# Two transformer layers on eight cores: query masks and shift copies on ScalarE, row maxima over two banks, the first residuals in PSUM, the softmax scale in the exponential, and a new order of work

## Chip, cores and metric

One Trainium2 chip, all 8 cores. Each core does two of the 16 sequences of the batch and never talks to another core. The time is device microseconds (us) of the slowest core, so one late core sets it.

## What is computed

Every sequence has 128 tokens of 128 features (f32). Two decoder layers follow each other, each with self-attention, cross-attention to a context of 128 tokens, and a mixture of experts. Cut to what matters:

```
# layer 0: post-norm, biases, no mask.       layer 1: pre-norm (rmsnorm), no bias, masked.
for st in (self, cross):                     # 4 attention stages in all: st = 0, 1 | 2, 3
    q, k, v = x@wq+bq, kv@wk+bk, kv@wv+bv    # 16 heads of 8 features
    p = softmax(q @ k.T / sqrt(8))           # 128 x 128 for each head
    x = layernorm(x + (p @ v) @ wo + bo)     # layer 1: x = x + ..., rmsnorm ahead of the stage
# mixture of experts: 8 experts (layer 1: 8 and a shared one), hidden width 512, the two best gates
x = x + sum_e gate[e] * (act(x @ w1[e] + b1[e]) @ w2[e] + b2[e])   # relu | silu
```

A key that the mask blocks gets the score -65504, as in the reference, and is treated apart from the others in stages 2 and 3.

## The kernel before

**Tiling.** The tokens of one sequence fill the 128 partitions or the 128 columns of a tile, so one core has two independent streams of work, b = 0 and b = 1. Each stream has four PSUM banks of 512 f32 columns: SC[0] and SC[1] (scores, hidden layers), OB and TB (everything else).

**Order.** The order of all work is one list, `ORDER` (from line 91), of pieces `name.b.numbers`. Every engine walks the whole list and issues the pieces that are its own. So each engine does its pieces strictly in the order of the list, and a piece whose inputs are late holds up all later pieces of its engine. The weights and masks come by DMAs from SyncE's queue (lines 317 to 335) in a fixed order that waits for no computation: stage 0's weights, inputs, stage 1's weights, the eight experts of layer 0, the masks (line 330), the rest.

**One attention stage**, by its pieces (`st` is the stage):
- `kproj`, `qproj`, `kh`, `ab`, `ka`, `kc`, `kb`, `va` (TensorE; ScalarE; VectorE; GpSimd): project keys, values and queries. To score 4 heads with one matmul the keys are spread to a tile A (4 copies, each with all but one group of 8 rows zeroed, lines 765 and 1048), and the queries to a tile QA of two copies j = 0, 1, each with half of the 32-row quarters zeroed.
- `qh` (ScalarE, line 646 or 650): writes the rounded, scaled queries QH. `qa` (VectorE, line 780): two multiplications of QH by a mask column give QA. `qf` (ScalarE): unrounded queries QF. `ql` (GpSimd, lines 1056 and 1060): QF - QH gives what rounding lost, and two masked multiplications put it in QB.
- `s1` g = 0..3 (TensorE, line 409): scores with the queries in the partitions, one bank each (SC[0], SC[1], OB, and SC[0] again). `mx` g (VectorE, line 786): the row maxima of one bank, 4 of them from 512 columns. `nm` a = 0, 1 (line 794 or 798): minus the maxima of one half of the heads. `nt` (TensorE, line 433): transposes them. `sc` (ScalarE, line 657) and `sd` (VectorE, line 810): copy the two parts of that into QB, so that the shift is a row of the next matmul.
- `s2` u = 0..3 (TensorE, lines 465 to 470): scores with the keys in the partitions, less the maxima. `ex` (ScalarE, line 666): exponential. `av` (TensorE, line 481): times the values. `ot0`, `ot1`: copies to SBUF. `tk` (TensorE, line 493): four transposes, after both copies.
- `nr` (VectorE, lines 832 to 840): divides by the sums. `hb`, `at`, `op` (TensorE, ScalarE, TensorE): transpose back, copy, output projection.
- `rs` (VectorE, line 874): adds the residual to the projection, then the moments (lines 853 to 857) or the squares (lines 846 and 849). `pw` (GpSimd, line 1087): power -1/2. `yn`, `fm`, `ns`: normalise (line 862 or 903), transpose, scale to the next stage's input XT. `af` (GpSimd): the token-major copy X.

In stages 0 and 1 TensorE also multiplies zeros (`keep_clock`, line 348) 3 times ahead of `s1`, 2 ahead of `s2` and 3 ahead of `fm`.

**Masks.** `masks.0` is one VectorE piece. It waits for the DMA of the masks and makes MZ, MA and MF from them (lines 910 to 926), which are first used in stage 2. In the list before it comes in the first expert's work of layer 0, behind all of stage 1's maxima:

```python
def blocked_keys():
    dve.wait_ge(m_in, 16)            # the masks' DMA, line 330
```

**Experts.** `h` (line 530), `hr`/`hs` (activation), `y` (line 550), `ad` (line 988), with `lg`, `rank`, `gates` for the gates. `j1`, `j2` are the norm between the layers. When the last expert of a sequence is added, SyncE sends it out: first it waits for b = 0, then for b = 1 (line 339).

Of the kernel before, what the change touches and what calls it, by code (L numbers as in the profile page):

```python
# [29 lines left out]
F32 = mybir.dt.float32  # L30
# [15 lines left out]
HALF = D // 2  # L46
# [11 lines left out]
V_BIAS = len(COLS) + 8  # L58
N_COL = V_BIAS + 2
LO, CM, QM = N_COL, N_COL + 1, N_COL + 1 + CS  # L60
SM = QM + JS
N_COLS = SM + CS
# [12 lines left out]
LN_STEPS = (3, 3, 6, 2, 2)  # L75
# [27 lines left out]
mx.0.1.3 s2.0.1.0 yn.1.0 ex.0.1.0 nm.0.1.1 af.1.0 ab.1.1 fm.1.0 nt.0.1.1 s2.0.1.1 ns.1.0 va.1.1
sc.0.1.1 sd.0.1.1 qproj.1.1 kc.1.1 ex.0.1.1 s2.0.1.2 qh.1.1 s2.0.1.3 ex.0.1.2 qa.1.1 av.0.1.0
av.0.1.1 ex.0.1.3 kb.1.1 av.0.1.2 ot0.0.1 qf.1.1 s1.1.1.0 av.0.1.3 mx.1.1.0 s1.1.1.1 ot1.0.1
s1.1.1.2 ql.1.1 mx.1.1.1 tk.0.1 nm.1.1.0 s1.1.1.3 nr.0.1 nt.1.1.0 sd.1.1.0 sc.1.1.0 hb.0.1
mx.1.1.2 s2.1.1.0 at.0.1 mx.1.1.3 op.0.1 ex.1.1.0 nm.1.1.1 rs.0.1 s2.1.1.1 av.1.1.0 ex.1.1.1
nt.1.1.1 sd.1.1.1 pw.0.1 sc.1.1.1 av.1.1.1 yn.0.1 ot0.1.1 af.0.1 fm.0.1 s2.1.1.2 ns.0.1 s2.1.1.3
# [1080 lines left out]
```

## Time and profile before

| | us |
|---|---|
| median of 3 runs | 161.18 (160.95 to 161.38) |
| the profiled execution, its time | 160.65 |
| the same execution, span of its slowest core (6) | 158.9 |
| its other cores' spans | 155.9 to 158.0 |
| TensorE busy on core 6 | 145.9 (92%) |
| VectorE, ScalarE, GpSimd busy | 104.5, 76.4, 48.6 |

The time of an execution is some 1.75 us above the span of its slowest core. A time in a row is counted from the start of the span of that row's core. A duration with "x8" beside it is that of eight instructions drawn together, and such stretches of a matmul overlap their neighbours by its latency.

### The profile page before, as it was taken

Reading aid. Unit: us, or ns where it says so; the run is one execution under the profiler, and the core shown is the slowest. Engines: PE = TensorE matmul, PEld = TensorE weight load, DVE = VectorE, ACT = ScalarE, POOL = GpSimd, SP = SyncE. Lnnn points to the kernel's source line nnn. Section 1 sums busy time; section 2 is a strip of 40 time slices with the busy share of each in tenths; the row PEclk is TensorE's granted clock in tenths of the full one; section 3 lists DMA queues with packets and bytes.
Section 4 is the critical chain, followed back from the end, with each engine's and each line's share of the span. In section 5 each row is a group of like instructions: output and inputs, shape, how many; then the busy total and the mean of one; then the engine's idle time right before and its main releaser. Section 6 shows DMA issues by size and latency. Waiting matters only on the chain.

```text
span 158.9 us, 3414 instructions; the slowest of 8 cores (155.9 to 158.9 us)
## 1 busy us (share of the span) xinstructions
PE 145.9 (92%) x1218; PEld 120.0 (76%) x1218; DVE 104.5 (66%) x320; ACT 76.4 (48%) x209; POOL 48.6 (31%) x94
## 2 busy tenths in 40 slices
PE   6997799979999999999999939999689999999993
PEld 1954566646578999999997717696458899999993
DVE  0459785695957542663776798684897764757563
ACT  3644356548355665648537503637408334424330
POOL 4575706839230030110902189201750010000000
PEclk9999999999999999999999995999999999999999
DMA  5999999899950000000000000000000000000001
GB/s 141 166 232 268 248 333 239 288 322 308 319 192 5 0 0 0 4 0 0 4 2 0 0 2 4 0 0 4 0 0 0 6 0 0 0 4 0 0 4 33
DMA packets 7088, 12.42 MB, mean 78 GB/s; under 512 B 920, under 2 KB 2080, under 8 KB 7072
## 3 DMA queue, kind: packets, MB, share of 16 engines
q1 hardware_dynamic: 6784, 12.13, 27.1%
q8 instruction: 10, 0.16, 0.4%
q10 hardware_dynamic: 288, 0.08, 0.2%
q14 instruction: 6, 0.05, 0.1%
HBM read 12.07 MB, written 0.13 MB: 77 GB/s over the span
## 4 chain that ended last, share of the span: by engine, by line
PE 79%; DVE 12%; issue 3%; DMA 2%; ACT 1%
PE SC L530 20%; PE TB L550 10%; PE OB L550 9%; DVE MX L786 6%; PE SC L468 5%; PE SC L470 4%; PE OB L481 3%; PE TB L378 3%; PE SC L409 3%; PE SC L465 3%; PE SC L363 2%; DMA XF<-x_feat 2%; PE TB L493 2%; PE TB L348 2%; PE SC L348 2%
## 5 line engine op out<-in xcount | busy, mean ns | idle before, releaser
L1087 POOL TENSOR_TENSOR RD<-RE,EXPN 128x1 f32<-128x1 f32 x12 | 6.6, 550 | 61.3 <-DVE RE L857 34.9
L666 ACT ACTIVATE PT<-SC 128x512 f32<-128x512 f32 x32 | 18.7, 597 | 12.8 <-PE SC L470 12.3
L702 ACT ACTIVATE HT<-SC,CV 128x128 f32<-128x128 f32 x64 | 18.1, 368 | 10.7 <-PE SC L530 7.2
L468 PE MATMUL SC<-QA,A 128*128 128x256 f32 x64 | 21.1, 354 | 2.2 <-ACT QB L657 1.0
L786 DVE TENSOR_REDUCE MX<-SC 128x4 f32<-128x512 f32 x24 | 16.1, 686 | 4.1 <-PE SC L409 3.7
L530 PE MATMUL SC<-XT,W1b 128*128 128x128 f32 x144 | 18.2, 276 | 0.1
L530 PEld LDWEIGHTS SC<-XT,W1b 128*128 128x128 f32 x144 | 17.1, 192 | 0.5 <-issue 0.5
L707 ACT ACTIVATE HT<-SC 128x512 f32<-128x512 f32 x18 | 10.5, 597 | 14.3 <-PE TB L550 7.2
L971 DVE SCALAR_TENSOR_TENSOR HT<-HT,SC 128x512 f32<-128x512 f32 x18 | 12.2, 684 | 7.7 <-ACT HT L707 7.5
L530 PE MATMUL SC<-XT,W1a 128*128 128x128 f32 x128 | 16.9, 278 | 0.0
L470 PE MATMUL SC<-QB,KB 128*128 128x256 f32 x64 | 16.6, 283 | 0.0
L468 PEld LDWEIGHTS SC<-QA,A 128*128 128x128 f32 x64 | 12.5, 195 | 4.5 <-issue 2.0
L530 PEld LDWEIGHTS SC<-XT,W1a 128*128 128x128 f32 x128 | 15.4, 192 | 0.6 <-issue 0.2
L1048 POOL TENSOR_SCALAR A<-AB,CV 128x256 fp32r<-128x256 f32 x24 | 11.7, 502 | 10.9 <-DVE AB L753 10.0
L470 PEld LDWEIGHTS SC<-QB,KB 128*128 128x128 f32 x64 | 12.4, 193 | 0.5
L409 PE MATMUL SC<-A,QA 128*128 128x512 f32 x24 | 12.1, 539 | 0.7 <-DVE MX L786 0.3
L780 DVE TENSOR_SCALAR QA<-QH,CV 128x256 fp32r<-128x256 f32 x16 | 9.3, 619 | 3.4 <-ACT QH L646 3.0
L550 PE MATMUL TB<-W2b,HT 128*128 128x128 f32 x80 | 10.6, 277 | 0.0
L550 PEld LDWEIGHTS TB<-W2b,HT 128*128 128x128 f32 x80 | 9.6, 192 | 0.2 <-issue 0.2
L683 ACT ACTIVATE XT<-OB,CV 128x128 f32<-128x128 f32 x10 | 4.0, 405 | 11.3 <-PE OB L511 11.2
L657 ACT ACTIVATE QB<-TB 32x128 fp32r<-32x128 f32 x16 | 4.3, 268 | 10.0 <-PE TB L433 9.5
L988 DVE SCALAR_TENSOR_TENSOR X<-OB,G,X 128x128 f32<-128x128 f32 x16 | 5.5, 349 | 5.4 <-PE OB L550 4.8
(149 smaller groups left out, 300.8 us busy)
## 6 DMA issues: line engine op xcount, KB each, us to landing
W1b<-w SPq DMA_DIRECT2D x9, 256.0 KB, 6.9
W2b<-w SPq DMA_DIRECT2D x9, 256.0 KB, 9.6
W1a<-w SPq DMA_DIRECT2D x8, 256.0 KB, 7.9
W2a<-w SPq DMA_DIRECT2D x8, 256.0 KB, 9.2
WA<-att_w SPq DMA_DIRECT2D x3, 384.0 KB, 10.7
RV<-rows SPq DMA_DIRECT2D x1, 548.0 KB, 8.7
MI<-masks SPq DMA_DIRECT2D x1, 512.0 KB, 10.6
WA<-att_w SPq DMA_DIRECT2D x2, 192.0 KB, 3.3
```

The source lines that it names most:

```text
L409: pe.matmul(o[:], QA[b][:, a, j, :], A[b][:, a], start=st < 2, stop=True, skip_group_check=True).then_inc(s1[b], 1)
L468: pe.matmul(half, A[b][:, a, 2 * c2 + cc, :], QA[b][:, a], start=st < 2, stop=False, skip_group_check=True)
L470: i = pe.matmul(half, KB[b][:, a, 2 * c2 + cc, :], QB[b][:, a], start=False, stop=True, skip_group_check=True)
L530: i = pe.matmul(SC[x % 2][b][:, c * S:(c + 1) * S], W1[l][:, e, c * 128:(c + 1) * 128], XT[(1, 4)[l]][b][:], start=True, stop=True)
L550: i = pe.matmul(y_bank(b, x), HT[x % 2][b][:, c, :], W2[l][:, e, c, :], start=c == 0, stop=c == HC - 1, skip_group_check=True)
L666: act.activation(PT[b][:, u, :], s2_bank(b, u)[:], ACT.Exp).then_inc(ex[b], 1)
L702: i = act.activation(HT[x % 2][b][:, c, :], SC[x % 2][b][:, c * S:(c + 1) * S], ACT.Relu, bias=B1[:, e, c:c + 1])
L707: act.activation(HT[x % 2][b][:].rearrange("p c t -> p (c t)"), SC[x % 2][b][:], ACT.Tanh, scale=0.5).then_inc(th[b], 1)
L780: i = dve.tensor_scalar(QA[b][:, :, j, :], QH[b][:], col(QM + j), None, ALU.mult)
L786: dve.tensor_reduce(MX[b][:, a, j, :], s1_bank(b, g)[:].rearrange("p (c k) -> p c k", c=CS), AX.X, ALU.max).then_inc(mx[b], 1)
L971: dve.scalar_tensor_tensor(HT[x % 2][b][:].rearrange("p c t -> p (c t)"), HT[x % 2][b][:].rearrange("p c t -> p (c t)"), 1.0, SC[x % 2][b] ...
L1048: i = pool.tensor_scalar(A[b][:, :, c, :], AB[b][:], col(CM + c), 1.0, ALU.mult, ALU.mult)
```

## The change

Five things, and the list `ORDER` is replaced as a whole.

1. **Queries.** QH, QL and the piece `qa` go. ScalarE writes the masked queries QA itself: `scale` is the mask column, `bias` a masked bias, with 4 activations of 128x128 in stages 0 and 1 (2 before) and 2 of 128x256 in stages 2 and 3 (1 before). QF is made in the same way, on 64 partitions, and GpSimd's `ql` is one subtraction of 64x512.
2. **Scale.** The factor 1/sqrt(8) moves from the queries to the exponentials (`scale=SCALE`); constants added to shifts are divided by it.
3. **Maxima.** One `mx` takes two neighbouring banks, 1024 columns, so there are 2 for each stage; both halves' `s1` must be there, and `s1` g = 3 waits for the first `mx`.
4. **Copies, sums.** `sd` moves from VectorE to ScalarE. `tk` is split into `tk0` (after `ot0`) and `tk1`. In stages 0 and 1 a new TensorE piece `ri` puts X into the PSUM bank of the output projection, which adds to it; line 874 goes there, and the moments and `yn` read PSUM. An extra column in X carries the epsilon, so line 849 goes. The norm between the layers has one vector pass fewer and one that runs beside `pw`.
5. **Order.** Stage 0 of b = 0 and b = 1 now runs side by side. `keep_clock` becomes pieces `w0` to `w3`, the same number. `masks.0` stands ahead of `mx.0.1.0`, the first maxima of stage 1. The last `ad` is now b = 0's.

```diff
-            def queries(b, st, dst, done):
+            def queries(b, st, dst, rows, done):
...
-                    for h in range(2):
-                        i = act.activation(dst[:, h, :], TB[b][:, h * S:(h + 1) * S],
-                                           ACT.Identity, scale=SCALE,
-                                           bias=CB[:, 4 * st + 2 + h:4 * st + 3 + h])
+                    for a, j in ((0, 0), (0, 1), (1, 0), (1, 1)):
+                        n = query_bias(st, JS * a + j)
+                        i = act.activation(dst[0:rows, a, j, :], TB[b][0:rows, a * S:(a + 1) * S],
+                                           ACT.Identity, scale=CV[0:rows, QM + j:QM + j + 1],
+                                           bias=CV[0:rows, n:n + 1])
...
-            def row_max(b, st, g):
-                a, j = divmod(g, JS)
-                dve.wait_ge(s1[b], 4 * st + g + 1)
-                dve.tensor_reduce(MX[b][:, a, j, :], s1_bank(b, g)[:].rearrange("p (c k) -> p c k", c=CS),
+            def row_max(b, st, a):
+                dve.wait_ge(s1[b], 4 * st + 2 * a + 2)
+                src = P[b][:, 512 * (1 - a):512 * (3 - a)]
+                dve.tensor_reduce(MX[b][:, a, :], src.rearrange("p (h k) -> p h k", h=JS * CS),
                                   AX.X, ALU.max).then_inc(mx[b], 1)
...
-                act.activation(PT[b][:, u, :], s2_bank(b, u)[:], ACT.Exp).then_inc(ex[b], 1)
+                act.activation(PT[b][:, u, :], s2_bank(b, u)[:], ACT.Exp,
+                               scale=SCALE).then_inc(ex[b], 1)
...
+            def residual_in(b, st):
+
+                pe.wait_ge(ot0[b], st + 1)
...
+                pe.matmul(OB[b][:, D:2 * D], ID, X[b][:], start=True, stop=False,
+                          skip_group_check=True)
...
-                for j in range(JS):
-                    i = pool.tensor_scalar(QB[b][0:HALF, :, j, :], QL[b][:],
-                                           CV[0:HALF, QM + j:QM + j + 1], 1.0, ALU.mult, ALU.mult)
-                i.then_inc(ql[b], 1)
+                pool.tensor_tensor(QB[b][0:HALF], QF[b][:], QA[b][0:HALF].bitcast(F32),
+                                   ALU.subtract).then_inc(ql[b], 1)
```

The part of the new list on which the prediction turns, from b = 0's entry to stage 1 on, the lines around `masks.0` whole:

```diff
-qf.0.1 kb.0.1 qa.0.1 nr.1.0 s1.0.1.0 s1.0.1.1 ql.0.1 mx.0.1.0 s1.0.1.2 hb.1.0 kproj.1.1 at.1.0
...
-y.0.0.0 gates.0.0 masks.0 gt.0.0 tk.1.1 gc.0.0 hr.0.0.1 b2.0.0 h.0.0.2 h.0.0.3 ad.0.0.0 hr.0.0.2
...
+qproj.0.1 kc.1.1 w3.1.0 qh.0.1 s1.0.1.0 qf.0.1 pw.1.0 s1.0.1.1 kb.1.1 masks.0 s1.0.1.2 ql.0.1
+mx.0.1.0 yn.1.0 s1.0.1.3 nm.0.1.0 fm.1.0 af.1.0 mx.0.1.1 nt.0.1.0 ns.1.0 w2.0.1 sc.0.1.0
+qproj.1.1 sd.0.1.0 nm.0.1.1 s2.0.1.0 qh.1.1 nt.0.1.1 s2.0.1.1 sd.0.1.1 s1.1.1.0 ex.0.1.0 s1.1.1.1
...
+af.0.1 ns.0.1 hb.1.1 lg.0.0 at.1.1 h.0.0.0 rank.0.0 op.1.1 h.0.0.1 hr.0.0.0 rs.1.1 w3.1.1 le.0.0
...
+hr.1.1.8 y.0.1.7 hs.1.1.8 ad.1.1.7 y.1.1.8 ad.0.1.7 y.0.1.8 ad.1.1.8 ad.0.1.8
```

No DMA is changed but that of the constants, which has a few more columns, and no place in a DMA queue.

## Rows read from the trace of the kernel before

**Rows 1.** Spans and mean granted clock of four of the cores.
```profile
core 0: 158.0 us, clock 0.968
core 1: 157.6 us, clock 1.000
core 6: 158.9 us, clock 0.989
core 7: 155.9 us, clock 1.000
```

**Rows 2.** Busy time by stretch on core 6: columns PE, PEld, DVE, ACT, POOL, then PEclk.
```profile
55.00:60.00 5.00, 5.00 (x48) 5.00 (x46) 1.89 (x8) 3.52 (x13) 1.47 (x3) 1.00 0.00 0
...
88.00:96.00 8.00, 5.52 (x33) 3.88 (x33) 6.70 (x22) 2.75 (x8) 4.67 (x8) 0.96 0.00 1
96.00:100.00 4.00, 3.98 (x19) 3.31 (x19) 3.28 (x7) 1.78 (x5) 3.81 (x7) 0.66 0.02 4
...
112.00:118.00 6.00, 4.12 (x20) 2.07 (x19) 5.35 (x14) 1.37 (x5) 4.77 (x9) 1.00 0.00 0
```

**Rows 3.** Core 7: issue and landing of the masks' DMA.
```profile
L330 SPq DMA_DIRECT2D MI<-masks x1: 1054/1054/1054, 22.4 to 22.4; - x1
...
DMA to landing us min/median/max: 11.7/11.7/11.7
```

**Rows 4.** Core 6: the same DMA.
```profile
L330 SPq DMA_DIRECT2D MI<-masks x1: 768/768/768, 21.0 to 21.0; - x1
...
DMA to landing us min/median/max: 10.6/10.6/10.6
```

**Rows 5.** Timeline of core 6, VectorE: first and last of the masks' seven instructions.
```profile
50.26 0.49 DVE L910 TENSOR_SCALAR MZ<-MI 128x256 f32<-128x256 int32 x2
...
52.44 0.17 DVE L926 TENSOR_TENSOR MF<-MF 128x4 f32<-128x4 f32 x1
```

**Rows 6.** Timelines of core 7: stage 1's first maxima, layer 0's first expert.
```profile
28.36 1.29 DVE L786 TENSOR_REDUCE MX<-SC 128x4 f32<-128x512 f32 x2
...
44.82 1.14 PE L530 MATMUL SC<-XT,W1a 128*128 128x128 f32 x8
```

**Rows 7.** Timelines of core 6: the same two, then b = 1's last pieces of stage 1.
```profile
30.74 1.29 DVE L786 TENSOR_REDUCE MX<-SC 128x4 f32<-128x512 f32 x2
...
47.19 1.14 PE L530 MATMUL SC<-XT,W1a 128*128 128x128 f32 x8
48.25 0.62 PE L481 MATMUL SC<-PT,VA 128*9 128x128 f32 x16
...
50.80 0.60 PE L493 MATMUL TB<-CV,OT 128*128 128x128 f32 x4
```

**Rows 8.** Groups by line and shape, core 6: busy us, mean ns, idle before.
```profile
L786 DVE TENSOR_REDUCE MX<-SC 128x4 f32<-128x512 f32 x24 | 16.1, 686 | 4.1 <-PE SC L409 3.7
L918 DVE TENSOR_REDUCE MF<-MA 128x2 f32<-128x256 bf16 x2 | 0.7, 416 | 0.0
L780 DVE TENSOR_SCALAR QA<-QH,CV 128x256 fp32r<-128x256 f32 x16 | 9.3, 619 | 3.4 <-ACT QH L646 3.0 <-ACT QH L650 0.3
L646 ACT ACTIVATE QH<-TB,CB 128x128 fp32r<-128x128 f32 x8 | 2.5, 370 | 0.6 <-PE TB L378 0.6
L1056 POOL TENSOR_TENSOR QL<-QF,QH 64x256 f32<-64x256 f32 x8 | 5.9, 735 | 0.8 <-ACT QF L646 0.8
L1060 POOL TENSOR_SCALAR QB<-QL,CV 64x256 fp32r<-64x256 f32 x16 | 7.7, 488 | 0.8
L657 ACT ACTIVATE QB<-TB 32x128 fp32r<-32x128 f32 x16 | 4.3, 268 | 10.0 <-PE TB L433 9.5
L874 DVE TENSOR_TENSOR RR<-OB,X 128x128 f32<-128x128 f32 x4 | 1.2, 290 | 1.0 <-PE OB L502 0.9
```

**Rows 9.** TensorE's wait ahead of stage 2 of b = 1, core 6.
```profile
PE SC L408 <- DVE VA L775: 1.3, 1, 1.3
```

**Rows 10.** SyncE's timeline at the end, core 6: the two output DMAs' issue.
```profile
156.18 1.03 SPq L339 DMA_DIRECT2D out<-X  x2
```

More of the change, by code:

```diff
@@ L57 @@
 AW = 6 * D
[L58 to L62, printed above, removed]
+K_BIAS, KL_BIAS, Q_BIAS = len(COLS), len(COLS) + 4, len(COLS) + 8
+V_BIAS = Q_BIAS + 4 * JS
+LO = V_BIAS + 2
+CM = LO + 1
+SM = CM + CS
+QM = SM + CS
+N_COLS = QM + JS
 C_ID, C_GW, C_B1 = N_COLS, N_COLS + D, N_COLS + D + 2 * NE
@@ L74 @@
 AFTER = (0, 1, 3, 4)
-LN_STEPS = (3, 3, 6, 2, 2)
+LN_STEPS = (2, 2, 4, 1, 1)
 def norm_base(i):
@@ L103 @@
[L103 to L108, printed above, removed]
@@ L196, in two_layers @@
         BEF = RV[:, R_BEF:].rearrange("p (i j) -> p i j", i=NE)
-        X = each("X", [128, D])
+        XE = each("X", [128, D + 1])
+        X = [t[:, 0:D] for t in XE]
         XT = [each(f"XT{i}", [128, S]) for i in range(5)]
@@ L243, in two_layers, with banks @@
         GTT = each("GTT", [NE, S])
[L247 to L252 removed]
+        P = [ctx.enter_context(nc.psum_tensor(f"P_{b}", [128, 4 * 512], F32)) for b in range(NB)]
+        def banks(i):
+            return [P[b][:, 512 * i:512 * (i + 1)] for b in range(NB)]
+        OB, SC, TB = banks(0), [banks(1), banks(2)], banks(3)
         x_in, c_in, m_in, t_in, wq_in = sig("x_in"), *map(sem, ("c_in", "m_in", "t_in", "wq_in"))
@@ L344, in _, with keep_clock @@
         def _(pe):
-            def keep_clock(bank, n):
+            def keep_clock(b, k, st=0):
+                if k == 0:
+                    bank = OB[b]
+                elif k == 1:
+                    pe.wait_ge(ab[b], st + 1)
+                    bank = SC[0][b]
+                elif k == 2:
+                    pe.wait_ge(mx[b], 2 * st + 1)
+                    bank = SC[1][b]
+                else:
+                    pe.wait_ge(an[b], st + 1)
+                    bank = TB[b]
+                n = (4, 3, 2, 3)[k]
                 for _ in range(n):
@@ L611, in _ @@
             act.wait_ge(cols_in, 16)
-            act.wait_ge(c_act, 1)
-            for a in range(2):
-                act.activation(CB[:, 4 * a:4 * a + 2], col(key_bias(a, 0), 2), ACT.Copy,
-                               scale=col(LO)).then_inc(c_act, 1)
-                act.activation(CB[:, 4 * a + 2:4 * a + 4], col(query_bias(a, 0), 2), ACT.Copy,
-                               scale=SCALE).then_inc(c_act, 1)
-            act.wait_ge(c_act, 5)
             def mask_identity():
@@ L1137, with by_quarter @@
     twice = lambda v: np.concatenate([v[..., h * HALF:(h + 1) * HALF] for h in (0, 0, 1, 1)], -1)
+    p = np.arange(128)
+    def by_quarter(v):
+        v = v.reshape(-1, 2, 1, 128)
+        keep = (p // 32 % JS == np.arange(JS)[:, None])[None, None]
+        return np.where(keep, v, np.float32(0)).reshape(len(v), -1)
     stages = []
@@ L1147 @@
     by_half = lambda v: list(twice(v).reshape(2, 128))
-    p = np.arange(128)
     picks = [p >= HALF] + [p % 32 // HD == i for i in range(CS)] + \
-        [p // 32 % JS == j for j in range(JS)] + [p % 32 == i for i in range(CS)]
+        [p % 32 == i for i in range(CS)] + [p // 32 % JS == j for j in range(JS)]
     in_cols = [p0(v) for v in COLS[:4]] + [p1(v) for v in COLS[4:]]
-    for s in ("sa", "ca"):
-        in_cols += by_half(p0(f"{s}_bk")) + by_half(p0(f"{s}_bq"))
+    k_cols = [v for s in ("sa", "ca") for v in by_half(p0(f"{s}_bk"))]
+    in_cols += k_cols + [np.where(p >= HALF, v, np.float32(0)) for v in k_cols]
+    in_cols += [v for s in ("sa", "ca") for v in by_quarter(twice(p0(f"{s}_bq"))).reshape(-1, 128)]
     in_cols += [p0(f"{s}_bv")[in_r] for s in ("sa", "ca")]
```

264 lines of the change are left out of this document (124 added, 140 removed).

## The prediction

> **What bounds the kernel now.** I read the spans of the cores first [rows 1]. The time is that of the slowest core, and the cores lie 3 us apart, so what a change does has to be followed on more than one of them. Then the busy time by stretch [rows 2]: inside the experts TensorE has no gap (5.00 of 5.00 us), and there only fewer matmuls would help; the change removes none. The gaps are where attention stands alone: 2.5 us of 8 idle at 88 to 96, then 1.9 of 6 at 112 to 118, with VectorE nearly always busy there (6.70 and 5.35 us) and the granted clock down to 0.66 at 96 to 100. The rest is stages 0 and 1, ahead of the first expert. That expert starts at 44.82 on core 7 and at 47.19 on core 6; the first maxima of stage 1 start at 28.36 and 30.74 [rows 6, 7]. Both cores need the same 16.45 us between the two, so this stretch is a fixed chain, and a core's lead or lag is made before it.
>
> Last I read when the masks arrive. Their DMA is issued at 22.4 on core 7 and lands 11.7 us later, at **34.1**; on core 6 it is 21.0 + 10.6 = **31.6** [rows 3, 4]. Nobody waits for it now: its first reader starts at 50.26 [rows 5].
>
> **The change, part by part.**
>
> *The masks' new place.* In the new list VectorE meets `masks.0` ahead of `mx.0.1.0`. SyncE's queue waits for no computation and its order is unchanged, so the landing stays where it is. VectorE stands until 34.1 on core 7, does the masks' seven instructions in 2.35 us (50.26 to 52.61) [rows 5], and starts stage 1's first maxima at 36.45. Before it was 28.36 [rows 6]: **+8.1 us** on core 7. On core 6 it is 31.6 + 2.35 = 33.95 against 30.74 [rows 7]: +3.2. What is queued behind the waiting piece: `mx.0.1.0`, then `yn.1.0`, and so b = 1's whole way to stage 1 too. TensorE can issue only `s1.0.1.0` to `s1.0.1.2` and then stands at `s1.0.1.3`, which needs the first maxima. Neither stream can cover for the other. The 2.35 us that leave their old place lay beside dense matmuls and are worth nothing there.
>
> *From those maxima to the first expert.* I walked the new list from `mx.0.1.0` with durations of the trace. One `mx` takes 1024 columns: between two copies of the 512 row, 1.37, and one, 0.69; the step from 416 ns at 256 columns to 686 at 512 [rows 8] extends to 1.23, which I take. Two of those replace four of 0.69, so VectorE saves 0.3 us a stage, and the second half's maxima come 0.2 to 0.5 later, because `s1` g = 3 now waits for 1.23 instead of 0.69. The queries: `qa` goes (two of 0.62 [rows 8], with a handoff), against two more ScalarE activations ahead of `s1`, +0.5 to +0.74 (370 ns each, overlapped by a third), and two more behind them in `qf`. GpSimd's `ql` goes from 0.74 + 2 x 0.49 to one subtraction of twice the columns, between 0.74 and 1.5: no later than before, and the maxima stand ahead of its reader. `sd` joins `sc` on ScalarE, 268 ns [rows 8] in series instead of a queue on VectorE: at worst +0.27 for each half, at best -0.3; I take nothing. The residual pass, 290 ns [rows 8], leaves the tail for a matmul that is hidden before it. The split of `tk` saves some 0.2 at the tail. In the walk ScalarE is what holds this stretch, since b = 1's `qh` and `qf` stand among b = 0's four exponentials; the first expert comes 16.05 us after the maxima, **-0.4** against 16.45. Lowest bound: 16.45 less `qa`, the residual and the tail split, 14.5; highest: 16.45 plus four more activations of 0.37, 17.9.
>
> *What is left over.* When the first expert starts now, b = 1 still has half of its products with the values and its four transposes to do (0.62 and 0.60 [rows 7]), in between experts. In the new order these are done. TensorE is dense from there on, so this counts in full: **-1.1** with the overlap taken off.
>
> *The clock.* TensorE stands for several microseconds at the masks' wait on core 7. Before the stretch at 0.66 it had stood 2.5 of 8 us [rows 2], so I expect the lower of its two levels (1.2 GHz against 2.4) behind the wait. What that costs I take from cores 0 and 1: granted clock 0.968 and 1.000, spans 158.0 and 157.6 [rows 1]: **+0.4**. The Trainium skill's "TensorE: Matmul & The Clock Gate", section "Terms", charges the throttled time times the lost share; on core 0 that would be 0.032 x 158 = 5 us, and the spans do not agree. By that rule an estimated 4 us at half rate would cost 2.0 and the sum would be 165.6.
>
> *Stages 2 and 3.* TensorE's wait for `va` ahead of stage 2 of b = 1 (1.3 us [rows 9]) is not cured: with `qa` gone, the list puts b = 0's output path of stage 2 (`hb`, `op`) ahead of `s1.1.2.0`, and `nr.0.2` stands behind both streams' `va` and `ab` on VectorE. I get `s1` there 0.4 later than now. In stage 3 of b = 1, `qa` stood alone between `qh` and `s1`, and 2.0 are won, but `mx.1.3.0` (1.23) is now ahead of `yn.0.4`, so that the first expert of layer 1 comes only 1.0 earlier. Bounds: nothing, and all the idle time of the two gaps, 4.4 [rows 2]. The walk says **-1.0**. The norm between the layers is shorter by some 0.6 us of VectorE, beside dense experts: nothing.
>
> *The start.* Side by side, stage 0 of b = 0 is 1 us slower and that of b = 1 some 3 to 5 faster. On all cores this ends ahead of the masks' landing, and the wait takes it. So it is zero in the sum. Likewise the scale in the exponential: an operand of an instruction that is there anyway.
>
> *The end.* The last `ad` is now b = 0's, and SyncE issues b = 0's output first. Now the first issue is over when the last `ad` comes; then both follow it. Two issues take 1.03 us together [rows 10]: between 0.3 and 0.5 more, **+0.4**.
>
> **Sum, on core 7:** 155.9 + 8.1 - 0.4 - 1.1 + 0.4 - 1.0 + 0.4 = 162.3. On core 6: 158.9 + 3.2 - 0.4 - 1.1 - 1.0 + 0.4 = 160.0, with the clock's 0.4 already in its trace. So the slowest core becomes the one whose masks land last, not the one that is slowest now. The profiled execution took 160.65 for a span of 158.9, 1.75 more, so 162.3 + 1.75 = **164.0**. The median of the runs shown, 161.18, is 0.5 above the profiled one. I do not add that: other cores were late there, and here the landing decides.
>
> **The rivals.**
>
> *The wait is covered (faster).* If `masks.0` is reached only when the masks are there, because stage 0 of both streams takes longer than I think, or they land earlier, the 2.35 us fill a gap that VectorE has while the queries are made. My walk of stage 0 brings core 6 to the maxima at 31.85, 1.1 later than now. Then 158.9 + 1.1 - 0.4 - 1.1 - 1.0 + 0.4 = 157.9, or 159.6 as a time. The same comes out with the wait if the gaps of stages 2 and 3 close nearly whole (-4.4 instead of -1.0 gives 160.6). For it: VectorE loses 1.24 + 0.3 + 0.6 us of work in every stage, and it is the busiest engine in the gaps [rows 2]. Against: the landing is read from two cores, 34.1 and 31.6, and core 7 was at its maxima at 28.36. The point that decides is a landing later than some 29.5 us on the core in question. Chance 0.25.
>
> *It comes out even.* Wait and gains cancel: a latest landing of 32 instead of 34.1 and 1.5 more won in stages 2 and 3 give 162.3 - 2.1 - 1.5 + 1.75 = 160.5 to 161.5. Chance 0.09.
>
> *ScalarE becomes the bound (slower still).* It gets 4 more activations in each of stages 0 and 1 of each stream, 16 x 0.37 = 5.9 us, plus 16 copies of 0.27 in all stages. If these stand ahead of the exponentials in every stage, the 16.05 become 17.9 and each later stage loses 0.3: 164.0 + 1.9 + 0.6 = 166.5. Against: ScalarE is busy for only 2.75 of 8 and 1.37 of 6 us in the gaps [rows 2]. Chance 0.11.
>
> **How the numbers follow.** The forecast has chance 0.55; its own range is 162.0 to 166.0: the landing's place by 1 us, the chain from 14.5 to 17.9, stages 2 and 3 from 0 to -3, which do not all fall on one side. A measurement of this kernel can tell about 0.3% from no change, 160.7 to 161.7. Faster takes the first rival and no part of the forecast: 0.25. Same: 0.09. Slower: 0.55 + 0.11 = 0.66. The range for 8 in 10 leaves out half of the faster case below and the tail of the slowest above: 159.6 to 166.2.
>
> **What the changed profile would show.** VectorE's MZ (line of `blocked_keys`) is released by the DMA of the masks, with some 2 to 6 us of idle time before it, at 30 to 34 us; the first `mx` of stage 1 follows 2.35 us behind the landing on every core, and the slowest core is one with a late landing. TensorE is idle ahead of the fourth `s1` of stage 1. From that `mx` to the first expert it is about 16 us. One `mx` takes 1.2 us. The first `h` of layer 1 comes about 1 us sooner, counted from the first `h` of layer 0, plus the 1.1 of what is left over. The prediction is wrong if the MZ instruction shows no wait for the DMA, if the masks land before 30 us on all cores, or if the idle time ahead of stages 2 and 3 of b = 1 is gone.

## The result and the profile after

| | before | after |
|---|---|---|
| median, us | 161.12 | **173.64** (172.95 to 174.55) |
| ratio, 95% interval | 1 | 1.078 (1.073 to 1.083) |
| spans of the cores, us | 155.9 to 158.9 | 166.6 to 172.7 |
| forecast, range | | 164.0, 159.6 to 166.2 |

The kernel before was run again beside the changed one, hence 161.12 and not 161.18. The change costs 7.8%. The sign was forecast, the size was not: 2.8 us were expected, 12.5 came. Some executions are disturbed, with part of the cores slower at a lower clock: ratios and times below are of undisturbed ones, and the profiles of e2 and k1, which are of disturbed ones, are not read.

The spans of four cores after, as in [rows 1]:

```profile
core 3: 172.7 us, clock 0.960
...
core 5: 166.6 us, clock 0.980
core 6: 169.8 us, clock 0.960
core 7: 168.3 us, clock 0.990
```

Every core is slower than the slowest of before. The masks' DMA on core 3, the slowest, against [rows 3, 4]:

```profile
L331 SPq DMA_DIRECT2D MI<-masks x1: 1017/1017/1017, 23.1 to 23.1; - x1
...
DMA to landing us min/median/max: 10.6/10.6/10.6
```

It lands at 33.7. The timeline of VectorE on core 3 around it: the masks' instructions of [rows 5], then the maxima of [rows 6].

```profile
30.98 0.15 DVE L862 TENSOR_SCALAR RE<-MV 128x1 f32<-128x1 f32 x1
33.77 1.08 DVE L912 TENSOR_SCALAR MZ<-MI 128x256 f32<-128x256 int32 x2 [2.63 <-DMA MI<-masks]
34.77 1.75 DVE L913 TENSOR_SCALAR MA<-MI 128x1024 bf16<-128x1024 int32 x1
36.55 0.75 DVE L920 TENSOR_REDUCE MF<-MA 128x2 f32<-128x256 bf16 x2
...
37.69 1.22 DVE L798 TENSOR_REDUCE MX<-P 128x8 f32<-128x1024 f32 x1
```

The wait of the forecast is there: 2.63 us idle, ended by the DMA. But the masks then take 3.9 us (33.77 to 37.69) and not 2.35. MA took 0.69 at its old place and takes 1.75 here. GpSimd on the same core, at the same time:

```profile
33.46 1.04 POOL L1062 TENSOR_SCALAR KB<-A 64x1024 fp32r<-64x1024 f32 x1
34.56 1.41 POOL L1054 TENSOR_TENSOR QB<-QF,QA 64x512 fp32r<-64x512 f32 x1
```

TensorE's waits on core 3, and the stretches by busy time (columns as in [rows 2]):

```profile
PE P L414 <- DVE MX L798: 6.2, 3, 4.9
PE P L413 <- DVE MX L798: 3.1, 2, 1.8
PE P L511 <- DVE AN L847: 1.2, 2, 1.1
```

```profile
30.00:35.00 5.00, 3.06 (x16) 1.72 (x15) 2.02 (x7) 3.35 (x9) 4.87 (x10) 1.00 0.98 298
35.00:40.00 5.00, 1.03 (x4) 0.85 (x5) 4.41 (x10) 0.00 (x0) 1.58 (x3) 0.74 0.99 308
40.00:45.00 5.00, 5.00 (x27) 3.86 (x26) 1.60 (x3) 3.97 (x11) 0.29 (x1) 0.58 1.02 333
...
100.00:105.00 5.00, 3.10 (x12) 1.41 (x12) 4.64 (x9) 0.85 (x4) 4.76 (x7) 1.00 0.01 2
105.00:110.00 5.00, 4.52 (x20) 3.50 (x21) 2.13 (x5) 3.78 (x12) 1.67 (x2) 0.66 0.00 0
...
125.00:130.00 5.00, 2.76 (x14) 1.70 (x14) 4.29 (x8) 1.28 (x5) 1.82 (x2) 0.95 0.00 0
130.00:135.00 5.00, 5.00 (x36) 4.49 (x36) 1.35 (x5) 2.56 (x6) 0.00 (x0) 0.70 0.00 0
```

The waits for the maxima were 0.5 us in all before (core 6); now they are 9.3. On this core each stretch in which TensorE has stood (1.03 busy of 5, 3.10, 2.76) is followed by one in which it is busy for 4.52 to 5.00 of 5 us at a granted clock of 0.58 to 0.70 (its lower level is 0.5). Core 7 has stood too (2.75 of 5 at 100 to 105, and again at 120 to 125), and shows 1.00 behind it:

```profile
105.00:110.00 5.00, 4.94 (x36) 3.54 (x37) 2.36 (x8) 3.82 (x10) 1.28 (x1) 1.00 0.00 0
...
130.00:135.00 5.00, 5.00 (x51) 4.22 (x49) 3.02 (x15) 2.60 (x5) 0.00 (x0) 1.00 0.01 3
```

The groups of core 3 that answer to [rows 8]:

```profile
L798 DVE TENSOR_REDUCE MX<-P 128x8 f32<-128x1024 f32 x16 | 19.4, 1221 | 10.2 <-PE P L414 10.1
...
L653 ACT ACTIVATE QA<-P,CV 128x128 fp32r<-128x128 f32 x16 | 5.9, 465 | 2.3 <-PE P L390 2.3
L653 ACT ACTIVATE QF<-P,CV 64x128 f32<-64x128 f32 x16 | 5.9, 468 | 0.0
...
L1054 POOL TENSOR_TENSOR QB<-QF,QA 64x512 fp32r<-64x512 f32 x8 | 10.3, 1284 | 13.8 <-ACT QF L653 6.9 <-ACT QF L658 6.9
```

The reduction of 1024 columns takes 1221 ns, as estimated (1.23), and the subtraction lies between its bounds. One QA takes 465 ns, not the 370 of QH that were taken for it: `scale` is now a column too. The masks' instructions, too, were dearer than taken. More than the prices, what did not hold is where the pieces stand.

To see where the time came from I cut each run in four on every core: the start to stage 1's first maxima (M), from M to layer 0's first expert, from there to layer 1's first expert, and from there to the end. Medians over the eight cores, from the timelines. With wide maxima M stands behind two score matmuls instead of one, some 0.2 us later. The runs e1 to h2 are described below.

| run | M | M to first expert | to layer 1's | to the end | ratio |
|---|---|---|---|---|---|
| before | 29.1 | 16.45 | 70.6 | 41.0 | 1 |
| after | 36.0 | 18.9 | 71.7 | 43.2 | 1.078 |
| e1, masks back | 33.2 | 19.3 | 71.7 | 43.2 | 1.060 |
| e9, one bank | 34.7 | 18.8 | 72.8 | 43.2 | 1.077 |
| e5, both | 32.3 | 18.1 | 73.1 | 41.7 | 1.055 |
| e8, e1 and clock kept | 32.9 | 19.3 | 71.7 | 41.6 | 1.051 |
| e6, e5 in the old order | 30.8 | 17.2 | 72.3 | 41.4 | 1.026 |
| e11, e6, copies back | 30.7 | 17.2 | 71.6 | 40.9 | 1.016 |
| e10, e6, queries back | 28.2 | 16.1 | 71.3 | 41.3 | 1.000 |
| e12, e6, both back | 29.4 | 16.2 | 71.1 | 40.9 | 0.999 |
| e4, two banks alone | 32.3 | 17.6 | 72.6 | 40.9 | 1.031 |
| e3, the change in the old order | 32.2 | 17.5 | 72.6 | 42.3 | 1.041 |
| e13, e12 in the new order | 35.5 | 18.6 | 73.2 | 41.8 | 1.078 |
| h1, old start, new rest | 31.5 | 20.7 | 72.7 | 43.2 | 1.061 |
| h2, new start, old rest | 33.2 | 19.0 | 72.0 | 41.3 | 1.042 |

### The profile page after: what moved, and what is told of

It is laid out like the page before. It is cut to its first block, busy times and chain, and to the rows that moved or that the text cites. A ratio compares the mean times of both kernels' runs of the same rounds, so it can differ in the third digit from the quotient of the medians.

```text
span 172.7 us, 3389 instructions; the slowest of 8 cores (166.6 to 172.7 us)
## 1 busy us (share of the span) xinstructions
PE 151.8 (88%) x1226; PEld 123.6 (72%) x1226; DVE 92.0 (53%) x260; ACT 91.4 (53%) x245; POOL 45.1 (26%) x80
## 4 chain that ended last, share of the span: by engine, by line
PE 66%; SPq 12%; DVE 9%; DMA 6%; ACT 2%; issue 2%; POOL 1%
PE P L540 19%; PE P L560 18%; DMA MI<-masks 6%; SPq L329 6%; PE P L469 4%; SPq L330 4%; PE P L482 4%; PE P L471 4%; PE P L414 3%; PE P L466 3%; PE P L390 2%; DVE MX L798 2%; PE P L413 2%; DVE SQ L853 1%; PE P L496 1%
## 5 line engine op out<-in xcount | busy, mean ns | idle before, releaser
L681 ACT ACTIVATE PT<-P 128x512 f32<-128x512 f32 x32 | 19.0, 598 | 12.2 <-PE P L471 11.7
L798 DVE TENSOR_REDUCE MX<-P 128x8 f32<-128x1024 f32 x16 | 19.4, 1221 | 10.2 <-PE P L414 10.1
L718 ACT ACTIVATE HT<-P,CV 128x128 f32<-128x128 f32 x64 | 18.2, 371 | 9.9 <-PE P L560 6.2
L469 PE MATMUL P<-QA,A 128*128 128x256 f32 x64 | 22.4, 371 | 0.5 <-ACT QB L676 0.3
L723 ACT ACTIVATE HT<-P 128x512 f32<-128x512 f32 x18 | 10.8, 598 | 17.6 <-PE P L540 16.7
L540 PE MATMUL P<-XT,W1b 128*128 128x128 f32 x144 | 19.7, 285 | 0.4 <-ACT XT L699 0.4
L540 PEld LDWEIGHTS P<-XT,W1b 128*128 128x128 f32 x144 | 18.2, 201 | 0.9 <-issue 0.9
L560 PE MATMUL P<-W2b,HT 128*128 128x128 f32 x144 | 18.5, 276 | 0.0
L471 PE MATMUL P<-QB,KB 128*128 128x256 f32 x64 | 17.7, 297 | 0.0
L560 PEld LDWEIGHTS P<-W2b,HT 128*128 128x128 f32 x144 | 17.2, 192 | 0.2 <-issue 0.2
L540 PE MATMUL P<-XT,W1a 128*128 128x128 f32 x128 | 17.3, 278 | 0.0
```

The lines of the kernel that those rows point to most:

```text
L469: pe.matmul(half, A[b][:, a, 2 * c2 + cc, :], QA[b][:, a], start=st < 2, stop=False, skip_group_check=True)
L471: i = pe.matmul(half, KB[b][:, a, 2 * c2 + cc, :], QB[b][:, a], start=False, stop=True, skip_group_check=True)
L540: i = pe.matmul(SC[x % 2][b][:, c * S:(c + 1) * S], W1[l][:, e, c * 128:(c + 1) * 128], XT[(1, 4)[l]][b][:], start=True, stop=True)
L560: i = pe.matmul(y_bank(b, x), HT[x % 2][b][:, c, :], W2[l][:, e, c, :], start=c == 0, stop=c == HC - 1, skip_group_check=True)
L681: act.activation(PT[b][:, u, :], s2_bank(b, u)[:], ACT.Exp, scale=SCALE).then_inc(ex[b], 1)
L718: i = act.activation(HT[x % 2][b][:, c, :], SC[x % 2][b][:, c * S:(c + 1) * S], ACT.Relu, bias=B1[:, e, c:c + 1])
```

## The experiments

Fifteen kernels ran. Ratios are to the kernel before, run beside them on the same chip. Not all runs were on one chip, so where two runs are compared the difference of their ratios times 161 us is the better figure.

**1. The masks.** In e1 `masks.0` goes back into the first expert's work; in e2 it alone is moved in the kernel before.

```diff
-qf.0.1 pw.1.0 s1.0.1.1 kb.1.1 masks.0 s1.0.1.2 ql.0.1
+qf.0.1 pw.1.0 s1.0.1.1 kb.1.1 s1.0.1.2 ql.0.1
```

> The kernel after, with the one piece masks.0 moved out of stage 1, behind xb.0.0 in the first experts. Theory M (the masks' wait is most of the loss): the wait and the masks' 3.9 us on VectorE go, the first maxima of stage 1 come right behind their scores (34.1 instead of 37.7 on core 3), and the time falls by 3 to 4 us, to about 170. If M were the whole cause it would be 163 or less. Theory O (the new order itself is worse in every later stage too): at least 7 us above the kernel before stay, 168 or more, with the same 18.9 us from the first maxima to the first expert, and the same 43 us from layer 1's first expert to the end.

> The kernel before, with only masks.0 moved ahead of mx.0.1.0. Theory M: the landing (30 to 34 us) plus 2.4 to 3.9 us of masks sets the first maxima, 4 to 8 us later than now, and the time becomes 165 to 168. Rival (the streams cover for each other): b = 1 goes on in stage 0 meanwhile, and the time rises by less than 2 us, to under 163.

Measured: e1 170.6 us, 1.060 (1.053 to 1.066); e2 167.8 us, 1.042 (1.032 to 1.052). Alone the piece costs 6.7 us, between the 3.2 and the 8.1 that were forecast for it on cores 6 and 7. Inside the change it is worth 3.0, because the start is late there anyway: without the masks, M is at 33.2 in the new order, 29.1 before. So the wait explains a quarter of the loss.

**2. The maxima.** e4 is the kernel before with reductions of two banks. e3 has all edits with the old list, e6 is e3 with one-bank reductions. e9 and e5 are the change and e1 with one-bank reductions. The edit of e5, e6 and e9 (that of e4 is its reverse, on the kernel before):

```diff
-                dve.wait_ge(s1[b], 4 * st + 2 * a + 2)
-                src = P[b][:, 512 * (1 - a):512 * (3 - a)]
-                dve.tensor_reduce(MX[b][:, a, :], src.rearrange("p (h k) -> p h k", h=JS * CS),
+                dve.wait_ge(s1[b], 4 * st + g + 1)
+                dve.tensor_reduce(MX[b][:, a, CS * j:CS * j + CS],
+                                  s1_bank(b, g)[:].rearrange("p (c k) -> p c k", c=CS),
```

> The kernel before with the two-bank maxima alone. Theory E: the fourth s1 of each stage waits 0.5 us longer, seen as PE waits for MX in all eight stages; 162 to 164. Rival: VectorE saves 0.3 us in each stage and nothing waits longer; 160 to 161.3.

> All edits of the change but the order: the old list, with two-bank maxima at the place of the second one of each pair, the residual matmul and both halves of the transposes at the old place of tk, the clock keepers where they were. Theory O: the edits by themselves are worth a little, 157 to 161.5, since VectorE loses 12 us of work. Theory E (the edits cost: ScalarE's four activations, the wait of the fourth s1 for a 1.22 us reduction): 163 to 168.

> The changed kernel with two things undone: the masks' piece in the first expert, and maxima of one bank each (four reductions of 512 columns in place of two of 1024, at the place where the pair stood in the list; the fourth score matmul waits for the first of them alone). Against the run with only the masks moved back (170.6 us, ratio 1.060). Theory: the two-bank maxima are the largest remaining cost, as they were in the kernel before (4.8 us), so this comes to 165 to 166.5 us, the first expert starts at 49 to 51, and the waits for the maxima fall below 0.5 us each. Rival: the new order is what costs, and the two-bank maxima are hidden in it by the other stream; then it stays at 169 us or more.

> The changed kernel with only the maxima undone: one bank each, the masks in their new place. Theory that the costs add: the two-bank maxima are worth about 5 us in the new order as in the old one, and the masks' wait keeps its 3, so 168 to 169.5 us against 173.6. Rival: the masks' wait hides the maxima of stage 1, and the walk in stages 0, 2 and 3 has slack: 172 us or more.

Measured: e4 166.0 us, 1.031 (1.023 to 1.038); e3 167.7, 1.041; e5 169.6, 1.055 (1.047 to 1.064); e9 173.1, 1.077 (1.070 to 1.084). e4 and e3 confirm the theory that the wide reduction costs, and e4 is above its range of 162 to 164. e5 and e9 give the rival. In the order of before, the wide reduction costs 4.8 us by itself, where the walk had only the second half's maxima 0.2 to 0.5 later. (e4 also lays the four banks side by side; so does e12, which stands level with the kernel before, so the layout is not what costs.) TensorE's waits in e4, core 1, which before had 0.5 us for the maxima in all:

```profile
PE P L406 <- DVE MX L783: 2.7, 4, 1.1
...
PE P L405 <- DVE MX L783: 0.8, 1, 0.8
```

Score matmul 4 needs the bank of matmul 1. With one bank it waits for a reduction that can run beside matmuls 2 and 3; with two it waits until 2 is there and then for 1.22 us. But what it costs depends on the order: 4.8 us alone, 2.4 between e6 and e3, and between e5 and e1 (1.055, 1.060) and e9 and the change (1.077, 1.078) no more than the intervals allow for. My theory that the costs add fell with e9. By the table, the wide reduction in the new order (e5 to e1) loses 0.9 before M, 1.2 behind it and 1.5 at the end, and gives 1.4 back in the middle. All but the 0.9 is mostly where TensorE's clock falls (experiment 5): on the cores that show 1.00 in a stretch it takes 18.1 and 18.3 us behind M, 71.6 and 71.7 in the middle, and 41.7 at the end in both kernels. So the wide reduction by itself is not what makes the change slow.

**3. The work moved to ScalarE.** e6, with the old list and one-bank reductions, still has all other edits.

> All edits but the two-bank maxima, in the order of before, with the masks where they were. The same kernel with two-bank maxima took 167.7 us (ratio 1.041). Theory: the maxima are nearly all of that, and masked queries on ScalarE, shift copies on ScalarE, residuals in PSUM and the scale in the exponential come to nothing together: 160 to 162.5 us. Rival: the work moved to ScalarE, and GpSimd's subtraction of 512 columns beside VectorE's instructions (1.28 us where I had 0.74 as the lower bound), cost by themselves: 164 us or more, with waits of TensorE for the queries and for the normalised tokens above those of before.

Measured: 165.2 us, 1.026 (1.019 to 1.034): the rival, not my theory. Three kernels undo parts of it.

```diff
-                    for a, j in ((0, 0), (0, 1), (1, 0), (1, 1)):
+                    for h in range(2):
...
+            def queries_hi(b, st):
+                dve.wait_ge(qh[b], st + 1)
+                for j in range(JS):
+                    i = dve.tensor_scalar(QA[b][:, :, j, :], QH[b][:], col(QM + j), None, ALU.mult)
```

> The run with all edits but the two-bank maxima in the old order (165.2 us, ratio 1.026), with the queries made as before: two ScalarE activations of 128x128 each for QH and QF, two VectorE multiplications for QA, GpSimd's subtraction of 256 columns and two multiplications. Theory: four QA and four QF activations stand in line on ScalarE for 3.0 us (1.51 + 1.50 in stage 1, where it was 0.63 + 0.63 before), keys, shift copies and exponentials stand behind them, and that is most of the 4.2 us: so 161.5 to 163 us. Rival: what costs is the shift copy, the residual in PSUM or the moments that read it, and this stays at 164.5 or more.

> The same run (165.2 us) with only the odd shift copies back on VectorE. Theory: in series on ScalarE the second copy comes 0.3 us later for each half, in 16 places of which about half stand on TensorE's path, so 163 to 164.3 us. Rival: ScalarE has room for it, and VectorE is the busier engine there: 165 us or more.

> The same run (165.2 us) with both back: what is left of the change is the residual in PSUM, the two transposing pieces, the epsilon column, the shorter norm between the layers and the scale in the exponential, in the old order. Theory: these are small gains, 159.5 to 161 us, level with the kernel before or just below it. Rival: the moments and the normalisation that read PSUM, or the added matmul, cost: 162 us or more.

Measured: e10 161.2 us, 1.000 (0.996 to 1.005); e11 163.2, 1.016 (1.011 to 1.021); e12 160.6, 0.999 (0.996 to 1.002). The masked queries on ScalarE cost 4.2 us. e10 brings back GpSimd's three shorter instructions too, so a share of the 4.2 can be the wide subtraction's; the rows below show the share of ScalarE's queue in stage 0, and the two were not parted. The shift copies cost 1.7 while ScalarE has the queries too (the intervals overlap slightly), and nothing that can be measured without them. Timeline of ScalarE in e6, core 7, stage 0:

```profile
6.16 1.51 ACT L655 ACTIVATE QA<-P,CV 128x128 fp32r<-128x128 f32 x4
7.54 1.50 ACT L655 ACTIVATE QF<-P,CV 64x128 f32<-64x128 f32 x4
8.91 1.51 ACT L655 ACTIVATE QA<-P,CV 128x128 fp32r<-128x128 f32 x4
10.29 1.52 ACT L655 ACTIVATE QF<-P,CV 64x128 f32<-64x128 f32 x4
11.66 0.84 ACT L641 ACTIVATE KHM<-P,CV 128x128 fp32r<-128x128 f32 x2
12.53 0.27 ACT L668 ACTIVATE QB<-P 32x128 fp32r<-32x128 f32 x1
```

The same in e10, core 7:

```profile
5.74 0.63 ACT L658 ACTIVATE QH<-P,CV 128x128 fp32r<-128x128 f32 x2
6.25 0.63 ACT L658 ACTIVATE QF<-P,CV 128x128 f32<-128x128 f32 x2
6.75 0.64 ACT L658 ACTIVATE QH<-P,CV 128x128 fp32r<-128x128 f32 x2
7.25 0.66 ACT L658 ACTIVATE QF<-P,CV 128x128 f32<-128x128 f32 x2
7.75 0.86 ACT L644 ACTIVATE KHM<-P,CV 128x128 fp32r<-128x128 f32 x2
11.16 0.27 ACT L668 ACTIVATE QB<-P 32x128 fp32r<-32x128 f32 x1 [2.55 <-PE P L443]
```

In e10 ScalarE has stood idle for 2.55 us when the shift copy becomes possible. In e6 it comes out of an unbroken queue only at 12.53. TensorE's first score matmul of stage 0 with the keys in the partitions shows it, first in e6, then in e10:

```profile
13.57 0.36 PE L471 MATMUL P<-QA,A 128*128 128x256 f32 x1 [2.27 <-ACT QB L678]
```

```profile
12.20 0.36 PE L474 MATMUL P<-QA,A 128*128 128x256 f32 x1 [0.65 <-ACT QB L678]
```

The unrounded queries of 64 partitions take as long as those of 128 (four in 1.50 us), so halving the partitions saved nothing.

**4. The order.** From e6 to e5 only the list differs: 4.4 us by the medians, 4.7 by the ratios. e13 is the new list with queries and copies as before (`qa` put ahead of each stage's first score matmul). h1 has the old list up to layer 0's first expert and the new one behind it, h2 the reverse, both with e5's edits.

> The new order (masks in the first expert, one bank for each maximum) with the queries and the shift copies as before; the same in the changed form took 169.6 us (ratio 1.055). Theory: the new order by itself costs the 4 us that it costs with the ScalarE work in it, since stage 0 of both streams now competes for the same engines: 164.5 to 166.5 us. Rival: the order was made for the lighter VectorE and suffers only from the ScalarE queue, and then it comes to 162 us or less.

> All edits but the two-bank maxima; the old list up to layer 0's first expert, the new list behind it. The whole old list took 165.2 us, the whole new one 169.6. Theory: most of the new order's 4.4 us is made in stage 0, where both streams now stand at ScalarE together, so that here 1.5 to 2 are left: 166.5 to 167.3 us, with the first expert of layer 0 at 46.3 to 49.7 as in the old list. Rival: stages 2 and 3 and the end carry it: 168.5 us or more.

> The reverse: the new list up to layer 0's first expert, the old one behind it. Theory as above: 167.5 to 168.5 us, layer 0's first expert at 49.4 to 51.9, the stretch between the two layers' first experts 72.3 and the end 41.4 us. Rival: 166 us or less, if what is lost lies behind the first expert.

Measured: e13 173.1 us, 1.078; h1 170.9, 1.061 (1.056 to 1.066); h2 168.0, 1.042 (1.036 to 1.049). e13 is above both its theory and its rival. It says that the new order is no gain with either form; as the place of `qa` was my choice, it says no more. h2 fits: by the ratios (1.042 against 1.026) a new start costs about 2.6 us of the 4.7. Its runs fall in two pairs, at 167.0 and 169.1; the profiled one is of the slower pair and shows M at 33.2 against 30.8 and then 19.0 against 17.2. h1 was to have its first expert where e6 has it, and did not: 20.7 us behind M instead of 17.2. The join of the two lists is the likely reason. The new list does what is left of b = 1's stage 1 ahead of the expert, the old one behind its beginning, so in h1 both the old start and this work stand in front. That makes h1 useless for what it was made for, but it measures another term: the work pulled forward costs 3.4 us in front, and the stretch behind it, from which it is gone, stays at 72.7 (72.3 in e6, 73.1 in e5). Its end, 43.2 on six cores, is the clock's (experiment 5).

**5. The clock.** e8 is e1 with multiplications of zeros for b = 1 in stages 2 and 3, k1 is e12 with such for both streams.

> The run with only the masks moved back (170.6 us), with multiplications of zeros added for b = 1 in stages 2 and 3: three ahead of the first score matmul and six ahead of the fourth, which waits for the maxima. Theory: part of the loss between the last attention stage and the end is TensorE at the lower of its two levels behind those waits, so the stretch from layer 1's first expert to the end falls from 43.2 us to 41.7 on the cores that show 43.2, the granted clock at 125 to 135 rises to 0.9 or more, and the whole comes to 169 us. Rival: the granted clock stays as it is or the added matmuls come in the way, and the time is the same within 0.5 us or longer.

> The run with queries and shift copies back (160.6 us, ratio 0.999), with three multiplications of zeros ahead of the first score matmul and three ahead of the transposition of the normalised tokens, in stages 2 and 3 of both streams. Theory: the stretches at 0.66 to 0.79 behind TensorE's waits go, and with them 0.5 to 1 us on the cores that show them, so 159.5 to 160.2 us. Rival: the added matmuls stand ahead of ready work, or the granted clock is at 1.00 there on most cores already (it is on core 0 of that run), and the time is the same or longer.

Measured: e8 169.0 us, 1.051 (1.044 to 1.058), and the last part 41.7 on every core, where e1 has 43.2 on most. Stretches of core 3, in e1 and then in e8:

```profile
125.00:130.00 5.00, 4.82 (x32) 4.36 (x32) 1.88 (x4) 2.87 (x9) 0.00 (x0) 0.66 0.00 0
```

```profile
120.00:125.00 5.00, 4.07 (x24) 2.39 (x23) 4.57 (x10) 0.94 (x4) 1.72 (x2) 1.00 0.00 0
125.00:130.00 5.00, 5.00 (x52) 4.25 (x51) 2.81 (x11) 3.92 (x9) 0.00 (x0) 1.00 0.01 3
```

The theory held: 1.5 us of e1's end are clock. k1 went the other way: 162.5 us, 1.008 (1.004 to 1.011). Its cores show a mean clock of 0.99 to 1.00 in every run, where many of e12 show 0.97 to 0.98; so the clock was won, and the added matmuls cost more than it gave.

The traces also price the clock without an edit, because the cores of one execution run the same kernel. In e1, M to the first expert takes 18.3 us on core 5 and 19.2 to 19.3 on the seven others. Core 5, then core 3:

```profile
35.00:40.00 5.00, 3.71 (x20) 2.60 (x20) 2.70 (x5) 3.25 (x9) 1.83 (x3) 1.00 0.99 299
```

```profile
35.00:40.00 5.00, 3.95 (x16) 3.23 (x17) 2.93 (x5) 2.15 (x7) 2.06 (x3) 0.68 1.00 312
```

In h2, which has no wide maxima, it is 18.1 on the three cores at 1.00 and 18.9 to 19.1 on the others. The end takes 43.2 us on core 0 of e5 and 41.7 on core 1:

```profile
125.00:130.00 5.00, 5.00 (x44) 4.39 (x42) 2.22 (x8) 2.96 (x8) 0.00 (x0) 0.77 0.00 0
```

```profile
125.00:130.00 5.00, 5.00 (x52) 4.22 (x51) 2.68 (x11) 3.60 (x8) 0.00 (x0) 1.00 0.00 0
```

The end of e1, e5, e9, h1 and the kernel after is at one of these two lengths on every core: the long one on five, three, six, six and six of the eight. So a median of 43.2 against 41.7 in the table says how many cores fell to the lower level, not that the work grew. In the middle, the kernel after takes 71.7 us on five cores, and 72.8 to 72.9 on cores 0, 3 and 6, whose clock falls there. No version that ran is faster than the kernel before; e12 stands level with it.

## Why the prediction was wrong, step by step

Put in a row by what each undoing gave, from the change down: masks 2.9 us (1.078 to 1.060), two-bank maxima 0.7, within the intervals (to 1.055), the order 4.7 (to 1.026), queries on ScalarE 4.2 (to 1.000), shift copies 0.2, within the intervals (to 0.999). The sizes hold for this sequence; experiment 2 shows that another one would give the maxima more.

The forecast's own walk on core 7, beside core 7 after:

| term | forecast | measured |
|---|---|---|
| M | 36.45 | 36.13 |
| M to first expert | 16.05 | 18.85 |
| to layer 1's first expert | 68.1 | 71.7 |
| to the end | 41.4 | 41.6 |

The clock's +0.4 stands in none of these lines. The masks' landing was to make the slowest core, but beside core 7 the slowest, core 3, is 4.4 us longer: 1.6 in M, 1.1 in the middle and 1.6 at the end.

*The masks' new place: mechanism right, and M right by luck.* The masks landed at 32.8 on core 7 instead of 34.1 and then took 3.35 us instead of 2.35. On the slowest core, 33.7 and 3.9. The step took the piece's duration from a place with GpSimd idle (no instruction from 48 to 56 us before, core 6) and put it beside GpSimd's KB and its subtraction. That a core with a late landing would be the slowest was right (core 3).

*The start at zero: wrong.* It was said to end ahead of the landing and to be swallowed. The kernel without the masks (e1) has M at 33.2, 4.1 later than before, and undoing the masks gives back only 3.0. The zero was right in the sum with the masks, but it hid a cost of 4 us that e1 shows. By the table M goes from 29.1 to 28.2 in e10, then comes 2.6 later with the queries on ScalarE (e6), 1.5 with the order (e5) and 0.9 with the wide maxima (e1). Why the order costs its 1.5 is not shown.

*From the maxima to the first expert, -0.4: the step that failed first.* It came to +2.4, beyond the upper bound of 17.9. "ScalarE is what holds this stretch" was correct, but the walk let b = 1's queries fit between b = 0's exponentials. By the table e10, which has neither masked queries on ScalarE nor the new order, has the 0.4 less that was forecast (16.1); then the queries add 1.1 (e6) and the order 0.9 (e5). The last 0.75 is about 0.2 for the wide maxima and, for the rest, TensorE's lower clock, as the cores of e1 at 1.00 and at 0.68 show. The queries' step was sized too low as well: four QA take 1.51 us in a row where two QH took 0.63, so +0.88 against +0.5 to +0.74, and the same for QF. The second half's maxima "0.2 to 0.5 later" were sized from durations alone, without the wait of the fourth matmul for both of the first two.

*What is left over, -1.1: wrong sign.* By h1, doing that work ahead of the first expert costs 3.4 us in front and gives nothing behind. TensorE was full around these pieces before (8.00 of 8 us at 47 to 55, core 6), so the premise held and the gain still did not come; where it went is open. In the new list itself (e6 to e5) the stretch in front grows by 0.9 and the middle by 0.8. I had taken the work's own length as the price of its place.

*Stages 2 and 3, -1.0: wrong.* Together with the left-over work the middle was to be 2.1 shorter and is 1.6 longer on core 7, at a full clock. On core 3 the wait for `va` of [rows 9], which was said not to be cured, is gone, but three others are in its place: for AN (1.09 at 100.08), and twice for maxima which the fourth score matmul now needs (1.28 at 103.93, 1.80 at 128.14). The bounds, "nothing, and all the idle time", had no loss in them.

*The clock, +0.4: sized for the wrong core.* On core 7 it costs nothing in the middle and at the end, where it shows 1.00; what it lost at 35 to 45 lies in the chain above. On core 3, the slowest, the stretches at 0.66 and 0.70 come with 1.1 and 1.6 us against core 7. The rule of "TensorE: Matmul & The Clock Gate", section "Terms", in the Trainium skill gives an estimate of (1 - 0.66) x 5 = 1.7 and (1 - 0.70) x 5 = 1.5: in stretches where TensorE is full, the trace here agrees with it roughly. With the 1.0 that e1 shows for the first stretch, an estimate for core 3 is 3.7 us, more than the 3.0 that undoing the masks gave. I had taken 0.4 from whole spans of cores 0 and 1, whose low stretches may have lain in places with slack. That was the wrong comparison: part by part, core 0 was then 0.2 us longer than core 1 in the middle and 0.3 at the end.

*The end, +0.4.* The two outputs' issue starts 0.03 us after the last `ad`:

```profile
169.81 0.35 DVE L990 SCALAR_TENSOR_TENSOR X<-P,G,X 128x128 f32<-128x128 f32 x1 [0.54 <-PE P L560]
```

```profile
170.19 0.82 SPq L340 DMA_DIRECT2D out<-X  x2
```

As forecast; e5's last part is 0.3 longer than e6's.

*The rivals.* "ScalarE becomes the bound" (0.11, 166.5) names the queue that costs up to 4.2 us, priced there at 2.5. Its argument against, ScalarE busy for 2.75 of 8 us, looked at the gaps before late stages, while stage 0, where ScalarE was 4.24 of 5 us busy at 5 to 10 on core 0 already, was not looked at. "The wait is covered" did not occur: the wait shows on all eight cores, 0.5 to 3.4 us.

Not settled: which pieces of the new list cost the 2.6 us of its start, and whether a list made for ScalarE's heavier load could bring e6 under 1.000. Nor was the start of the new order tried with GpSimd's subtraction split in two.

## What to carry to other kernels

A part moved to an "idle" engine is priced by that engine's queue in the tightest stage, not by its share of the span: here 4 x 0.37 us twice over, ahead of a 0.27 us copy on which TensorE waited for 2.3 us. Fusing two reductions halves the count, but it also joins two waits; look first for who needs the first half alone. When a change adds a wait, run the change without the wait early: a visible wait that explains the sign can hide three times its size. Compare the cores of one execution stretch by stretch before you read a median: here a stretch has one of two lengths, by TensorE's clock.

## What the runs showed of the chip

Some of VectorE's instructions on SBUF last as long as the GpSimd instruction beside them. The timeline of VectorE in stage 2, core 3 after, then GpSimd's:

```profile
101.64 1.08 DVE L853 SCALAR_TENSOR_TENSOR SQ<-X 128x129 f32<-128x129 f32 x1
...
102.66 1.22 DVE L798 TENSOR_REDUCE MX<-P 128x8 f32<-128x1024 f32 x1
...
104.38 1.04 DVE L811 TENSOR_SCALAR NM<-MX,MF 128x8 fp32r<-128x8 f32 x1
```

```profile
101.30 1.27 POOL L1054 TENSOR_TENSOR QB<-QF,QA 64x512 fp32r<-64x512 f32 x1
...
103.35 2.05 POOL L1062 TENSOR_SCALAR KB<-A 64x1024 fp32r<-64x1024 f32 x2
```

SQ reads X twice from SBUF. It takes 1.08 us here and ends 0.15 behind the subtraction; the mean of its six was 0.34 before (core 6) and is 0.57 now. NM has 8 columns and takes 1.04 us, where its seven others on this core take 0.22 to 0.23, and TensorE waits for it for 0.63. It starts 0.02 us behind the second of the two KB instructions and ends 0.03 behind it; on all eight cores this one NM does so. MX, which reads PSUM, keeps its 1.22 in all 16. In the masks the same shows for one input: MA takes 1.75 beside the subtraction. On core 5 it took 0.67 although GpSimd ran its 128x256 A pieces then, so it is not enough that GpSimd is busy. The Trainium skill's "GPSIMD Engine Reference", section "Key points", says that GpSimd shares its SBUF interfaces with VectorE and that they contend when VectorE's instruction has two SBUF inputs or runs in a two-port mode. SQ agrees with the first; that MA's and NM's are the second was not tested. One subtraction of 512 columns in place of three shorter instructions was taken as "no later than before" in GpSimd's time; it is also 1.3 us during which an instruction of VectorE can be held up.
